# An LSTM over gathered rows: passes of four steps, and one tile of each pass copied row by row by SyncE

### What is the reference?

```python
h = jnp.maximum(_layernorm(x, axis=-1), 0.0)
seq = h[dst].reshape(6250, 32, 128)
def step(carry, x_t):                       # scanned over the 32 steps
    h, c = carry
    gates = x_t @ w_ih.T + h @ w_hh.T + (b_ih + b_hh)
    i, f, g, o = jnp.split(gates, 4, axis=-1)
    c = sigmoid(f) * c + sigmoid(i) * tanh(g)
    h = sigmoid(o) * tanh(c)
    return (h, c), None
x = x + h_last @ w_lin.T + b_lin
```

### What does the change do?

A pass has four steps instead of two, so there are 8 passes instead of 16, and the indices of a step lie in one of four buffers. In every pass but the first, the fourth tile (column 3) of the first unit of the fourth step is no longer gathered by GpSimd: SyncE copies its 128 rows, 32 after the tail of each of the four steps, into a space of its own that the first step had used for features. The addresses come as one more row of the starts for each pass. The waits of TensorE are counted anew.

```diff
+STEPS = 4
+COPIED_COLUMN = 3
-        self.body = 2 * self.width
-        self.passes = n_steps // 2
+        self.body = STEPS * self.width
+        self.passes = n_steps // STEPS
...
+    COPIED_TILE = TPG - 1
+    COPIED_ROWS = P // STEPS
+    COPIED_UNIT = (STEPS - 1) * sched.width
...
-        step_idx = sb("step_idx", [P, 2, n_tiles], I32)
+        step_idx = sb("step_idx", [P, STEPS, n_tiles], I32)
+        copied_starts = sb("copied_starts", [1, P], I32)
+        copied_rows = first_feat[:, 0, :]
...
+        def is_copied(i, k):
+            return k == COPIED_UNIT and not (isinstance(i, int) and i == 0)
...
+            def load_copied_starts(i):
+                sp.dma_start(copied_starts[:, :], tail_starts[bass.ds(n_steps + i, 1), :]
+                             ).then_inc(copied_starts_loaded, 16)
+            def copy_some(starts_of, dst_of, r0, r1, landed):
+                _, starts = nc.values_load_multi_w_load_instructions(
+                    starts_of(r0, r1), engines=[mybir.EngineType.SP], min_val=0, max_val=(n_nodes - 1) * ROW,
...
+                for r, start in zip(range(r0, r1), starts):
+                    sp.dma_start(dst_of(r).bitcast(U8), table_bytes[:, bass.ds(start, ROW)]).then_inc(landed, 16)
+            def copy_rows(i, s):
+                if s == 0:
+                    sp.wait_ge(copied_starts_loaded, 16 * i)
+                    sp.sem_inc(tails_cleared, 1)
+                    sp.wait_ge(rows_used, sched.full(i - 1, COPIED_UNIT) + 1)
+                    sp.sem_inc(tails_cleared, 1)
+                for r0 in range(COPIED_ROWS * s, COPIED_ROWS * (s + 1), LOADED):
+                    copy_some(lambda a, b: copied_starts[:, a:b], lambda r: copied_rows[r:r + 1, :],
+                              r0, r0 + LOADED, copied_landed)
...
             def load_steps(i):
-                for s in range(2):
-                    if isinstance(i, int) and i == 0 and s == 0:
+                for s in range(STEPS):
+                    first = isinstance(i, int) and i == 0
+                    if first and s == 0:
                         continue
-                    wait_from_one(sp, rows_used, sched.full(i, sched.width * s) - sched.full_width)
...
+                    if not first:
+                        sp.wait_ge(rows_used, sched.full(i, sched.width * s) - (STEPS - 1) * sched.full_width)
...
                     copy_tail(i, s)
+                    if not first:
+                        copy_rows(i, s)
+                if not (isinstance(i, int) and i == sched.passes - 1):
+                    load_copied_starts(i + 1)
...
                     for j in range(TPG):
+                        if is_copied(i, k) and j == COPIED_TILE:
+                            continue
                         pool.indirect_dma_start(
...
+                        if is_copied(i, k):
+                            pe.wait_ge(copied_landed, 16 * P * i)
```

More of the change, by code:

```diff
@@ L51, in last_step @@
     def last_step(self, i, k):
-        return isinstance(i, int) and i == self.passes - 1 and k >= self.width
+        return isinstance(i, int) and i == self.passes - 1 and k >= self.body - self.width
     def unit(self, i, k):
@@ L57, in full @@
     def full(self, i, k):
-        return (2 * self.full_width * i + self.full_width * (k // self.width)
+        return (STEPS * self.full_width * i + self.full_width * (k // self.width)
                 + sum(g != self.tail_group for g in self.groups[:k % self.width]))
@@ L84, in lstm_gnn @@
     tail = n_nodes - full_tiles * P
-    assert tail > 0 and full_tiles == 48 and n_steps % 2 == 0 and n_steps >= 6
+    assert tail > 0 and full_tiles == 48 and n_steps % STEPS == 0 and n_steps >= 3 * STEPS
     TPG = 4
@@ L93, in lstm_gnn @@
     TAIL_AT = BIG // 2
+    COPIED_TILE = TPG - 1
+    COPIED_ROWS = P // STEPS
     sched = Schedule([*range(TAIL_AT), BIG, *range(TAIL_AT, BIG)], BIG, n_steps)
-    assert 2 * BIG % SLOTS == 0
+    COPIED_UNIT = (STEPS - 1) * sched.width
+    assert sched.group(COPIED_UNIT) * TPG + COPIED_TILE == COPIED_COLUMN
+    assert STEPS * BIG % SLOTS == 0 and STEPS % 2 == 0
     table = nc.dram_tensor("gate_table", (n_tiles * P, gates), F32, kind="Internal").ap()
     ROW = gates * 4
-    tail_starts = nc.dram_tensor("tail_starts", (n_steps, P), I32, kind="Internal").ap()
+    n_starts = n_steps + sched.passes
+    tail_starts = nc.dram_tensor("tail_starts", (n_starts, P), I32, kind="Internal").ap()
     with ExitStack() as ctx:
@@ L169, in lstm_gnn @@
         tail_rows = sb("tail_rows", [P, 2, gates])
-        tail_idx = sb("tail_idx", [n_steps, P], I32)
+        tail_idx = sb("tail_idx", [n_starts, P], I32)
         row_starts = sb("row_starts", [1, 2, P], I32)
+        copied_starts = sb("copied_starts", [1, P], I32)
         cell = sb("cell", [P, GROUPS + 2, W])
@@ L196, in lstm_gnn @@
         biases_loaded = sem("biases_loaded")
-        idx_loaded = [sem(f"idx_loaded{s}") for s in range(2)]
+        idx_loaded = [sem(f"idx_loaded{s}") for s in range(STEPS)]
         ones_set = sem("ones_set")
@@ L232, in lstm_gnn @@
         tails_cleared = sem("tails_cleared")
+        copied_starts_loaded = sem("copied_starts_loaded")
+        copied_landed = sem("copied_landed")
         gathers_cleared = sem("gathers_cleared")
@@ L270, in first_bank, with tail_copies @@
             return INPUT if r == 1 else 4 * (first_units[r] % 2) + FORGET
+        def is_copied(i, k):
+            return k == COPIED_UNIT and not (isinstance(i, int) and i == 0)
+        def tail_copies(i, s):
+            return STEPS // 2 * i + (s + 1) // 2
         def raw_unit(i, k):
@@ L324, in _ @@
             table_bytes = table.bitcast(U8).rearrange("(a n) b -> a (n b)", a=1)
+            def load_copied_starts(i):
[4 more added lines that the diff above has]
+                    starts_of(r0, r1), engines=[mybir.EngineType.SP], min_val=0, max_val=(n_nodes - 1) * ROW,
+                    skip_runtime_bounds_check_because="the DMA itself checks the address of the row")
+                for r, start in zip(range(r0, r1), starts):
[9 more added lines that the diff above has]
+                              r0, r0 + LOADED, copied_landed)
             def copy_tail(i, s):
-                t = 2 * i + s
+                t, buf = STEPS * i + s, s % 2
                 if not (isinstance(i, int) and t == n_steps - 1):
-                    load_starts(t + 1, 1 - s)
-                sp.wait_ge(row_starts_loaded[s], 16 * (i + s))
+                    load_starts(t + 1, 1 - buf)
+                sp.wait_ge(row_starts_loaded[buf], 16 * tail_copies(i, s))
                 sp.sem_inc(tails_cleared, 1)
@@ L336, in copy_tail @@
                 for r0 in range(0, tail, LOADED):
[L337 to L344, removed]
+                    copy_some(lambda a, b: row_starts[:, buf, a:b], lambda r: tail_rows[r:r + 1, buf, :],
+                              r0, min(r0 + LOADED, tail), tail_landed[buf])
             def load_steps(i):
-                for s in range(2):
-                    if isinstance(i, int) and i == 0 and s == 0:
+                for s in range(STEPS):
+                    first = isinstance(i, int) and i == 0
+                    if first and s == 0:
                         continue
-                    wait_from_one(sp, rows_used, sched.full(i, sched.width * s) - sched.full_width)
[L352 to L355, removed]
+                    if not first:
+                        sp.wait_ge(rows_used, sched.full(i, sched.width * s) - (STEPS - 1) * sched.full_width)
+                    if not (first and s == 1):
+                        sp.dma_start(step_idx[:, s, :], steps[bass.ds(STEPS * i + s, 1), :, :].rearrange("a p n -> p (a n)")
                                      ).then_inc(idx_loaded[s], 16)
                     copy_tail(i, s)
+                    if not first:
+                        copy_rows(i, s)
+                if not (isinstance(i, int) and i == sched.passes - 1):
+                    load_copied_starts(i + 1)
             passes(sp, load_steps)
@@ L402, in gather @@
                         pool.indirect_dma_start(
-                            tail_rows[:, s, :], None, table,
+                            tail_rows[:, s % 2, :], None, table,
                             bass.IndirectOffsetOnAxis(
@@ L523, in output_bank_free @@
                 if sched.last_step(*past):
-                    pe.wait_ge(out_ready, past[1] - sched.width + 1)
+                    pe.wait_ge(out_ready, past[1] - (sched.body - sched.width) + 1)
                 elif is_split(*past):
@@ L547, in rows_in @@
                     def rows_in(q):
-                        tiles = ([(tail_rows[0:tail, s, :], tail)] if is_tail
-                                 else [(rows[:, slot, j, :], P) for j in range(TPG)])
+                        tiles = ([(tail_rows[0:tail, s % 2, :], tail)] if is_tail
+                                 else [(copied_rows if is_copied(i, k) and j == COPIED_TILE else rows[:, slot, j, :],
```

(21 more changed lines are left out.)

### Where does the old version spend its time?

How to read it: one execution, slowest core, us unless ns; L and a number is a source line. 1 busy time by engine, 2 the same in 40 slices (tenths; PEclk the granted TensorE clock), 3 DMA queues, 4 the chain that set the end, 5 groups by cost and what they waited for, 6 DMA issues and landing times.

```text
span 1958.7 us, 41238 instructions
## 1 busy us (share of the span) xinstructions
PE 1877.7 (96%) x11166; PEld 1536.7 (78%) x11166; DVE 1360.5 (69%) x2382; ACT 1424.3 (73%) x2565; POOL 1457.0 (74%) x1543
## 2 busy tenths in 40 slices
PE   8999999999999999999999999999999999999998
PEld 3478888888888887777877777778777777787787
DVE  8877677767776776766666666666666666666665
ACT  5876777777777777777777777777777777777765
POOL 6777777777777777777777777777777777777774
PEclk9999999999999999999999999999999999999999
DMA  9777777777777777777777777777777777777775
GB/s 293 237 206 214 208 215 215 215 215 214 213 215 213 215 214 214 214 214 214 214 213 214 213 214 214 213 214 214 214 214 214 214 214 214 214 214 214 215 224 177
DMA packets 152408, 422.13 MB, mean 216 GB/s; under 512 B 33684, under 2 KB 46408, under 8 KB 152288
## 3 DMA queue, kind: packets, MB, share of 16 engines
q0 software_dynamic: 120656, 393.58, 68.7%
q1 hardware_dynamic: 31482, 27.17, 4.5%
q10 hardware_dynamic: 150, 0.27, 0.1%
HBM read 404.84 MB, written 16.06 MB: 215 GB/s over the span
## 4 chain that ended last, share of the span: by engine, by line
POOL 47%; issue 21%; DVE 14%; ACT 10%; PE 5%; DMA 1%; SPq 1%; POOLq 1%; DVEq 0%; ACTq 0%
POOL rows L417 47%; DVE cell L962 4%; ACT cell L665 4%; DVE input_part L947 4%; ACT ps L659 4%; DVE h_lo L981 4%; PE ps L551 1%; PE ps L441 1%; DMA gate_table<-rows 1%; ACT tanh_c L694 1%; DVE ps L955 1%; PE ps L563 1%; PE ps L565 1%; PE ps L564 1%; DVE ps L976 1%
## 5 line engine op out<-in xcount | busy, mean ns | idle before, releaser
L417 POOL DMA_INDIRECT rows<-gate_table,step_idx x1488 | 1409.5, 947 | 457.8 <-issue 447.6
L551 PEld LDWEIGHTS ps<-ident,rows 128*128 128x128 f32 x5952 | 682.3, 141 | 206.7 <-issue 91.6
L551 PE MATMUL ps<-ident,rows 128*128 128x128 f32 x5952 | 790.6, 274 | 56.0 <-DMA rows<-gate_table,step_idx 38.6
L659 ACT ACTIVATE ps<-ps,bias_cols 128x512 f32<-128x512 f32 (+1 forms) x1235 | 759.6, 637 | 54.1 <-PE ps L565 45.8
L563 PE MATMUL ps<-h_hi,w_hh_hi 128*128 128x512 f32 x1488 | 651.2, 438 | 0.0
L564 PE MATMUL ps<-h_lo,w_hh_hi 128*128 128x512 f32 x1488 | 586.2, 394 | 0.0
L565 PE MATMUL ps<-h_hi,w_hh_lo 128*128 128x512 f32 x1488 | 585.4, 393 | 0.0
L694 ACT ACTIVATE tanh_c<-cell 128x512 f32<-128x512 f32 (+1 forms) x416 | 252.0, 606 | 433.3 <-DVE cell L962 429.6
L976 DVE TENSOR_TENSOR ps<-ps,tanh_c 128x512 f32<-128x512 f32 x372 | 260.3, 700 | 276.8 <-ACT tanh_c L694 276.7
L955 DVE TENSOR_TENSOR ps<-ps,cell 128x512 f32<-128x512 f32 (+1 forms) x403 | 268.5, 666 | 196.5 <-ACT ps L659 196.5
L565 PEld LDWEIGHTS ps<-h_hi,w_hh_lo 128*128 128x128 f32 x1488 | 279.5, 188 | 67.6
(11 more groups left out here) (63 smaller groups left out, 358.4 us busy)
## 6 DMA issues: line engine op xcount, KB each, us to landing
tail_rows<-gate_table SPq DMA_DIRECT2D x3286, 2.0 KB
rows<-gate_table,step_idx POOLq DMA_INDIRECT x1488, 3.7
gate_table<-rows SPq DMA_DIRECT2D x49, 256.0 KB
out<-x_sb SPq DMA_DIRECT2D x12, 256.0 KB
x_sb<-x SPq DMA_DIRECT2D x3, 768.0 KB, 10.3
step_idx<-steps SPq DMA_DIRECT2D x32, 24.5 KB, 3.0
rows<-x,step_idx POOLq DMA_INDIRECT x48, 3.4
x_sb<-x SPq DMA_DIRECT2D x1, 512.0 KB, 5.2
```

The costliest lines, as they stand in the source:

```text
L417: pool.indirect_dma_start(rows[:, slot, j, :], None, table, bass.IndirectOffsetOnAxis(ap=step_idx[:, s, g * TPG + j:g * TPG + j + 1].bitca ...
L551: last = nc.tensor.matmul(ps[:, base + q, j * P:j * P + m], src[:, q * hid:(q + 1) * hid], ident[0:m, 0:m], start=(j == 0), stop=first_ste ...
L659: return nc.scalar.activation(bank, bank, ACT.Sigmoid, bias=bias_cols[:, q:q + 1])
```

### How long did it take before?

| | |
|---|---|
| median time of 3 | 1960.63 us (1959.95 to 1963.2) |
| profiled execution: time, span | 1960.48 us, 1958.7 us |
| TensorE matmuls, busy | 1877.7 us (96%) |
| GpSimd, busy | 1457.0 us (74%) |
| ScalarE, busy | 1424.3 us (73%) |
| VectorE, busy | 1360.5 us (69%) |
| chain that ended last | GpSimd 47%, issue 21%, VectorE 14%, ScalarE 10%, TensorE 5% |
| granted TensorE clock | 0.999 of full speed |

### What was predicted before the run?

The prediction took GpSimd's gathers to set the pace, one per 1.255 us. Dropping seven takes 8.8 us off 1960.6 us, giving 1952 us, with 1949.5 to 1957 us as the range.

### What happened to the run time?

Run time stayed within half a per cent, down by 0.44%.

The changed kernel takes 1951.28 us (median, 1950.85 to 1952.01), the kernel before 1959.95 us in the same session (1958.89 to 1963.2). The ratio is 0.9956, with a 95% interval from 0.9945 to 0.9967: 8.7 us are gone. The profiled execution took 1951.41 us, with a span of 1949.6 us.

What follows compares the result with a forecast made beforehand.

Steps and rivals of the forecast that it cites:

- The price of a gather: GpSimd's gathers: each one dropped saves the rhythm of 1.255 us, not the busy 0.947 us; seven save 8.8 us.
- Room on TensorE: TensorE's matmuls: alone it needs about 56.5 us a step against 60.2 us for 48 gathers, leaving room for the gain.
- The load on SyncE: SyncE's row copies: 32 more rows take 12.9 us, making it busy for 58 us of a step of 59.9 us.
- The lead of the copies: SyncE's copies run about 35 us ahead of use, covering ten early steps that each fall behind by 1.5 us.
- The sum of the prediction: Whole kernel: seven gathers at 1.255 us, 8.8 us, come off 1960.6 us, giving 1952 us.
- The way to slower: SyncE's added rows: at 0.6 us each, a step needs 64 us and the kernel ends near 2040 us; slower 0.09.
- Indices and pass boundaries: GpSimd at step and pass starts: a little may be lost to late SyncE indices; fewer, longer passes give nothing more.

### Why was the prediction right, and which of its terms were off?

**The main cause.** From where TensorE has caught up with them until shortly before the last step, GpSimd's gathers set the pace of the kernel, and the change leaves seven of 1,488 out. With longer passes and four index buffers but all tiles gathered, the kernel took 1959.37 us, like the kernel before (0.9996, 0.9987 to 1.0005). With the seven gathers left out and nothing copied in their place it took 1951.22 us, like the changed kernel with its 1951.28 us. In the traces the last gather starts 9.5 us earlier (1926.0 against 1935.5 us), and what follows it is as long as before within 0.4 us. So the dropped gathers are the gain, and neither the pass length nor the copies move the time measurably.

**The price of a gather.** The prediction took 1.255 us for each, its rhythm and not its busy time of 0.947 us, because the rest was "issue", which the engine spends anyway. Seven of them are 8.8 us; 8.7 us were measured. By busy time alone it would have been 6.6 us. The interval of the ratio reaches from 6.5 to 10.8 us, so this time alone does not tell the two apart; the starts of the gathers do. With 28 gathers left out, the last one started 26.6 us earlier than with seven, 1.27 us for each of the 21. Whether the seventh gather counted is not shown: where TensorE last waits for a gather, at 1837 us, six have been left out, which are 7.5 us.

**Room on TensorE.** The prediction read from its matmul counts (730 in 120 us where it works off a backlog, 697 later) that TensorE alone needs about 56.5 us a step and would not stop the gain. That held, with 731 to 735 matmuls in such stretches of the changed kernel. That it is TensorE alone which needs this time was not shown: before the change, about 70% of the chain from 200 to 500 us lies on VectorE and ScalarE. The room is also smaller than the prediction had it, because it put the longer passes at nothing. In each of the three stretches with a jump back ahead of the catching up, TensorE did only 702 to 707 matmuls. Its first wait for a gather moved from 707 us to 888 us by the longer passes alone, and to 1100 us with seven gathers left out as well. With 28 gathers left out it lies at 1803 us, and matmuls waited for gathers for only 1.7 us, against 25.0 us in the changed kernel. That kernel took 1928.93 us where the gathers alone would have given 1925 us.

**The load on SyncE: the jump was left out.** The prediction gave SyncE 58 us of work in a step of 59.9 us. Where the loop doesn't jump, that was right: in the last pass, which is written out, a step took 58.0 us, with 11.5 to 12 us for the 32 rows and 1.4 us for their addresses. In the loop a step took 59.56 us on average, against 59.8 us that the gathers need, since about 6 us more go in each pass around the jump, which the prediction put at nothing. SyncE's wait of 348.2 us for TensorE ahead of its index loads is down to 0.4 us.

**The lead of the copies was sized far too high.** The prediction let SyncE fall behind by up to 35 us before it would hurt, a figure for which it showed no row. The last row of a copied tile was in fact issued 18.8 us ahead of its use in the first such pass and 6.3 us in the fourth. It shrank while TensorE was still working off its backlog, faster than the gathers; the loss, 12.5 us in twelve steps, stayed below the 1.5 us a step that the prediction had. From then on TensorE went at the gathers' pace, and the lead grew again, to 8.0 us in the sixth such pass and to 14.1 us in the last, in which SyncE makes no jump. The sum of the prediction didn't use this margin, so the time came out as forecast; but a few microseconds more on SyncE in each pass would, by these figures, have used it up.

**The way to slower** that the prediction named, SyncE setting the pace, is real. With each row copied twice a step of SyncE took 72.25 us, the kernel 2302.14 us, and TensorE waited 312.4 us for copied rows. The prediction put it at a copy price of 0.6 us a row. With their addresses the rows cost 0.40 to 0.42 us each, and the time was safe.

**Indices and pass boundaries.** The prediction allowed a little loss for indices that SyncE loads late, and no gain from fewer passes. GpSimd showed no wait for indices from the table's first step on, and the kernel with longer passes and all tiles gathered showed no gain from the passes.

**One issuer for another.** The change moved issuing work, not transfer work: the DMA engines are busy for 0.73 of a stretch before and after. The Trainium skill, "Perfetto Trace Analysis", section "DMA Optimizations", says that where an engine is busy with making descriptors, not the DMA engines with moving data, spreading the DMAs over other engines that can issue them may help. The trace agrees: the 8.7 us gained are about seven times GpSimd's 1.25 us, and the copies that took the place of seven gathers cost no time that can be measured.

### What carries over to other kernels?

If an issuing engine runs in one unbroken rhythm, count instructions and multiply by the rhythm, "issue" time included; then check the next engine's own pace before hoping for more. Idle time of another engine is a good place for the work, but the exchange is dear: one tile takes 1.25 us of GpSimd as one gather and 46 to 48 us of SyncE as 128 single rows (four times 11.5 to 12 us), 51 to 54 us with their addresses. When an engine is filled to the brim, follow the lead of its results over the whole run, pass by pass, and not only its busy share of a typical step. When a loop's body grows, look at every engine where it jumps back: here three of them paused, and the one that set the pace did not.

### What did the runs show of the hardware beyond expectation?

With a loop body of four steps, VectorE stood still for 2.8 to 3.7 us and ScalarE for 2.4 to 3.2 us at each of the five jumps back, 16.1 and 13.2 us in all, in "issue"; with two steps in the body neither shows such a group. The variant with all tiles gathered has them too (14.0 us on VectorE). SyncE has one as well: in the changed kernel 3.4 us go at the jump between two of its loads (1153.38 to 1156.74 us), against 0.45 us ahead of the last pass, which is written out. This fits the Trainium skill, "Runtime: NRT & Kernel Launch", section "Instruction fetch mechanics", which says that a taken branch to instructions outside the small window already fetched has to fetch them first. The trace agrees as far as its DMA queues of the kind "instruction" go (packets, MB, share; before, then after), which moved 1.1 MB before and 3.0 MB after:

```profile
q14 instruction: 104, 0.85, 0.1%
q8 instruction: 16, 0.26, 0.1%
```

```profile
q8 instruction: 98, 1.61, 0.3%
q14 instruction: 173, 1.42, 0.2%
```

The runs show the pauses and their place; that the longer body is too long for the window was not tried by itself. GpSimd, whose gathers set the pace, shows no such pause at the jump (its longest idle time in "issue" is 0.7 us), so here the pauses only delay the point at which TensorE catches up and narrow the lead of SyncE's copies.
